# Moving VectorE's branch steps, the unit table and the transposing transfers in a two-layer attention-and-FFN kernel

**Profiler page.** The page is one execution under the profiler, slowest core; times in us unless marked ns, Lnnn a source line. Parts: engine busy times, 40 slices in busy tenths (PEclk is TensorE's granted clock), DMA queues, the critical chain, the costliest instruction groups (busy, mean ns, idle before and its releaser), DMA issues. The chain is left out here.

```text
span 1450.5 us, 18546 instructions
## 1 busy us (share of the span) xinstructions
PE 1229.5 (85%) x5737; PEld 579.8 (40%) x5738; DVE 724.1 (50%) x1173; ACT 468.5 (32%) x616; POOL 221.5 (15%) x238
## 2 busy tenths in 40 slices
PE   1279799899998979989713299999999999999995
PEld 0034344444544424535313144444444444444442
DVE  7865887969679579697674122212122212212211
ACT  2335457465564554655331011111111111111110
POOL 0000000000000200003021512222232232232232
PEclk9999999999999989999855599999999999999998
DMA  6033486776845957558786386877989887944343
GB/s 258 29 116 106 141 271 194 225 240 203 290 160 170 148 173 257 188 182 228 222 177 200 75 193 148 161 183 134 162 191 196 143 197 141 193 91 90 72 78 54
DMA packets 241020, 242.29 MB, mean 167 GB/s; under 512 B 149840, under 2 KB 154192, under 8 KB 237840
## 3 DMA queue, kind: packets, MB, share of 16 engines
q1 hardware_dynamic: 97632, 167.72, 38.7%
q10 hardware_dynamic: 130368, 51.65, 20.0%
q0 software_dynamic: 12960, 22.15, 8.0%
HBM read 138.68 MB, written 69.65 MB: 144 GB/s over the span
## 5 line engine op out<-in xcount | busy, mean ns | idle before, releaser
L1148 PE MATMUL PS<-weights,xs 128*128 x1872 | 411.5, 380 | 29.6 <-DMA xs<-X 29.6
L1071 PE MATMUL PS<-xs,weights 128*128 128x512 f16 x1536 | 358.6, 390 | 27.5 <-DVE sg L901 16.2
L1148 PEld LDWEIGHTS PS<-weights,xs 128*128 128x128 f16 x1872 | 183.5, 98 | 251.3 <-issue 31.3
L1071 PEld LDWEIGHTS PS<-xs,weights 128*128 128x128 f16 x1536 | 152.3, 100 | 221.9 <-DVE sg L901 24.2
L974 DVE SCALAR_TENSOR_TENSOR A<-A,PS 128x1024 f32<-128x1024 f32 x39 | 47.6, 1221 | 348.7 <-PE PS L1148 324.2
L1083 PE MATMUL PS<-weights,hs 128*128 128x512 f16 x768 | 178.8, 383 | 0.0
L665 ACT ACTIVATE A<-PS 128x1024 f32<-128x1024 f32 x39 | 39.9, 1023 | 312.7 <-PE PS L1148 216.4
L892 DVE SCALAR_TENSOR_TENSOR halves<-raw,halves 128x512 f16<-128x512 f32 x139 | 92.2, 686 | 49.0 <-ACT halves L523 48.9
L985 DVE TENSOR_SCALAR V<-PS,outl 128x512 f32<-128x512 f32 x39 | 29.3, 751 | 164.7 <-PE PS L1162 152.8
L1083 PEld LDWEIGHTS PS<-weights,hs 128*128 128x128 f16 x768 | 75.2, 99 | 88.1 <-issue 4.1
L407 POOL TENSOR_SCALAR rt<-mv 128x4 f32<-128x4 f32 x16 | 3.7, 229 | 695.9 <-DVE mv L719 695.9
(11 more groups left out here) (147 smaller groups left out, 1093.0 us busy)
## 6 DMA issues: line engine op xcount, KB each, us to landing
weights<-e SPq DMA_DIRECT2D x96, 512.0 KB
raw<-ew SPq DMA_DIRECT2D x139, 256.0 KB, 4.1
e<-halves SPq DMA_DIRECT2D x139, 256.0 KB, 3.9
X<-ew SPq DMA_DIRECT2D x53, 256.0 KB, 4.2
e<-X SPq DMA_DIRECT2D x53, 256.0 KB, 3.1
V<-ctx_cm ACTq DMA_DIRECT2D x7, 1024.0 KB, 6.2
X<-w ACTq DMA_DIRECT2D x4, 1024.0 KB, 5.3
out<-X ACTq DMA_DIRECT2D x4, 1024.0 KB
```

What stands on the lines that cost most here:

```text
L1071: ins = te.matmul(bank(bk), wj[:, j, w, a, c * P:(c + 1) * P], xs[:, g % 2, b, c, :], start=(k == 0 and c == 0), stop=(k == 2 and c == C - 1))
L1148: ins = te.matmul(bank(n), xTt[k][:, b, c, :], weights_of(off, 2 * I // NT * c + n, a), start=(c == 0 and m == 0), stop=(c == C - 1 and m ...
```

**Old kernel.**

- median of three runs: 1453.9 us
- profiled execution: time, span: 1452.16 us, 1450.5 us
- TensorE matmul busy: 1229.5 us, 85%
- VectorE, ScalarE, POOL busy: 724.1, 468.5, 221.5 us
- mean granted TensorE clock: 0.942
- up of chunk 0 starts; resid behind chunk 63 starts: 109.66 us; 719.29 us
- first expert matmul starts: 824.2 us

**Reference program.**

```
x = x + tanh(g_xattn[0]) * wkv(w, u, layernorm(x), ctx)                 # scan over time
x = x + tanh(g_ffn[0])   * ffn(layernorm(x))                            # D=512, H=2048, Hadamard in the middle
x = x + tanh(g_xattn[1]) * wkv(time_decay, time_first, layernorm(x), ctx)
x = x + tanh(g_ffn[1])   * moe(layernorm(x))                            # 8 experts, top 2, I=1024
```

**Modification.** Four things change.

1. VectorE gets steps at place 2 of a chunk: ahead of the units after the first and of `w_low`. `den`, `num`, `mix` and `newton2` move there from place 3. These are four chunks of each branch.
2. The table `UNITS` has new numbers, with the same sum. Chunks 12, 22, 23, 29, 31, 33, 42, 43, 51, 52 and 53 lose one each (most of them have `k0`, `k1` or `den`), and chunks 17, 26, 37, 46, 47, 50, 57 and 60 to 63 have five in place of four.
3. The transposing transfers count on two semaphores, one for tiles 0 and 1 and one for tiles 2 and 3. `k0` waits for the first, `k1` for the second.
4. SP issues them before it waits for the low half of their chunk's first unit (chunks 10, 20 and 40), not after it and its store.

```diff
-UNITS = [[3, 2, 2, 0, 3, 1, 3, 3, 3, 4, 2, 2, 4, 2, 4, 4],
+UNITS = [[3, 2, 2, 0, 3, 1, 3, 3, 3, 4, 2, 2, 3, 2, 4, 4],
...
-         ("kT1", 3, 1), ("e1", 3, 2), ("k1", 3, 3), ("ln", 4, 1), ("den", 4, 3), ("rec", 4, 3), ("num", 5, 3), ("mix", 6, 3),
-         ("yT0", 8, 0), ("add0", 8, 0), ("yT1", 8, 1), ("add1", 9, 0), ("r2", 9, 2), ("newton2", 9, 3), ("norm2", 10, 1),
+         ("kT1", 3, 1), ("e1", 3, 2), ("k1", 3, 3), ("ln", 4, 1), ("den", 4, 2), ("rec", 4, 3), ("num", 5, 2), ("mix", 6, 2),
+         ("yT0", 8, 0), ("add0", 8, 0), ("yT1", 8, 1), ("add1", 9, 0), ("r2", 9, 2), ("newton2", 9, 2), ("norm2", 10, 1),
...
+        xs_in = [sem(f"xs_in{n}") for n in range(2)]
...
-                                           xr[:, i, :, :].rearrange("p s d -> p (s d)")).then_inc(s["xs_in"], 16)
+                                           xr[:, i, :, :].rearrange("p s d -> p (s d)")).then_inc(xs_in[i // 2], 16)
...
             for u in range(NU):
+                if u in due:
+                    to_channels(due[u])
                 sp.wait_ge(s["unit_lo"], u + 1)
                 sp.dma_start(e16[u * P:(u + 1) * P, :].rearrange("p (s n) -> p s n", s=2), pairs[PLACES[u][0]]).then_inc(unit_out[PLACES[u][0]], 16)
-                if u in due:
-                    to_channels(due[u])
                 load_units(u)
...
                     if pres_before(b):
-                        ve.wait_ge(s["xs_in"], 16 * TILES * pres_before(b))
+                        ve.wait_ge(xs_in[0], 32 * pres_before(b))
                     scan(layer, SQ, E1, (0, 1))
                     bonus(layer, E1, SQ, (0, 1))
                 elif step == "k1":
                     ve.wait_ge(s["e1_done"], 2 * b + 2)
+                    if pres_before(b):
+                        ve.wait_ge(xs_in[1], 32 * pres_before(b))
                     link(ve.tensor_tensor(ch(V, 2, 2), ch(E1, 2, 2), ch(V, 2, 2), MUL))
...
                 if g >= 1 and j == 0:
                     resid(g - 1)
+                for step in steps_beside(g, j, 2):
+                    run(*step)
                 for u in units[1:]:
                     unit_low(u)
...
                     if j == 0 and g >= 1:
-                        te.wait_ge(s["xs_in"], 16 * TILES * g)
+                        te.wait_ge(xs_in[0], 32 * g)
+                        te.wait_ge(xs_in[1], 32 * g)
```

More of the change, by code:

```diff
@@ L234, in build @@
             v_in stats_done r0_done newton_done norm_done side_full e1_done scan_done den_done ln_done rec_done
-            y_done y2_done add_done xh_done xl_done kt_done raw_done xrh_done xrl_done xs_in
+            y_done y2_done add_done xh_done xl_done kt_done raw_done xrh_done xrl_done
             a_done b_done sil1_done hid_done hh_done hl_done down_done resid_done
```

**After the run.** Change in run time: -0.68%.

The changed kernel takes 1441.9 us (median of 8 runs, 1439.3 to 1446.7); beside it the kernel before took 1453.0. The ratio is 0.9932, 95% interval 0.9913 to 0.9951: 9.9 us faster, give or take 2.8. One run of the kernel before was slow, 1587.4 us; it counts in its median and not in the ratio, so the two medians lie 11.1 us apart and not 9.9. The forecast was 1448, in a range of 1439 to 1457. The profiled run has a span of 1439.9 us and a time of 1441.6, where before had 1450.5 and 1452.2. The mean granted clock is 0.942 in both.

The account below looks back on a forecast made before the run. VectorE was taken to set the pace from `k1` to `add0`, TensorE waiting in small pieces. 11.0 + 4.0 - 8.5 + 1.7 - 2.3 = 5.9 us less than 1452.2, 1446.3; plus 1.7 for the median, 1448; range 1439 to 1457.

Parts of the forecast that it names:

- 1. Transposes: At `k0` of ("post", 1): earlier issue and two semaphores for group 3's transposes gain 11.0 us, bounds 6.5 and 12.4.
- The rival that the transposes land with the scatter: At `k0` of ("post", 1): landing follows POOL's scatter, not the issue; gain 6.5, not 11.0, time 1452.5; chance 22%.
- 2. The order gives nothing at `add0`: Each branch: steps ahead of low halves gain nothing at `add0`; the `yT0` wait moves to `yT1`, about 3 us.
- 3. Earlier `add0`: Between `k1` and `add0`: fewer low halves, 0.63 us each, and filled `w_low` waits gain 4.0 us, bounds 1 and 5.8.
- 4. The clock: Behind `yT1`: half clock after waits of about 3 us costs 1.7 us in five branches, -8.5, bounds 0 and -10.2.
- 5. Chunks 29 and 30: Chunk 29 loses its last, late-loaded unit, so TensorE's 1.80 us wait at chunk 30 goes: 1.7 us gained, bounds 0 and 1.8.
- 6. Chunks 60 to 63: Extra units behind late loads in chunks 60 and 61 delay the gate's `rank`: -2.3 us, `rank` waiting 4 to 8 us.
- that the clock holds: Behind the six `yT1`: waits cost only their length, none or one followed by half speed; time 1441; chance 18%.
- late loads: In ("post", 1) a high half waits over 5 us for its load, 7 of 11.0 us lost, time 1457.3; chance 13%.

Follow-up runs that it names:

- the twelve matmuls in front of the wait: Changed kernel plus 12 zero-adding matmuls before the `yT1` wait in five branches, all but ("pre", 2): 1438.3 us, ratio 0.9895 to the kernel before.
- the rows of the twelve matmuls: Changed kernel plus 12 unused matmuls at each of the six `yT1`, standing behind the wait for `add0`: 1459.3 us, ratio 1.0003 to the kernel before.

**Why the prediction came out as it did.**

The forecast had 5.9 us less than the profiled run before, and it was 10.6. The largest term was right, and so was the mechanism against it; what was missing is gain in small places. Everything but the transposes was forecast as a loss of 5.1 us and measured as one of 0.9, give or take 2.3. The time came out in the range because the transposes are most of it.

**1. Transposes: right.** 11.0 forecast, 11.3 measured alone, 11.8 from `kT1` to `up`. Of the working one step was off: with the old place the second tile landed 7.0 us ahead of the fourth, not 5.0. That the interval around them gained 9.0 us, just what 11.0 - 0.3 - 1.7 gives, is partly luck: 11.8 came and 2.8 went. The rival that the transposes land with the scatter was half true: they do (11 to 13 us), and it doesn't matter.

**2. The order gives nothing at `add0`: right.** `yT0` waits nowhere, `yT1` 2.7 to 4.9 us in each branch. The order alone costs 11.7 us, where 2.1 - 8.5 = -6.4 was forecast, and in the company of the other parts 2.9 to 5.3 by the times.

**3. Earlier `add0`: mostly right, with one term mis-sized.** ("pre", 1) was to gain 2.1 and gained 2.4. ("pre", 2) was to gain 0.6 and lose a slow clock, 1.7: -1.1, as measured. ("post", 0) was to lose 0.3 with its fifth unit in chunk 26, and lost 2.3, though its interval had no slow clock. The timelines of ScalarE and VectorE there:

```profile
361.69 0.63 ACT L524 ACTIVATE halves<-raw 128x512 f16<-128x512 f32 x1 [2.53 <-DMA raw<-ew]
```

```profile
362.35 0.69 DVE L895 SCALAR_TENSOR_TENSOR halves<-raw,halves 128x512 f16<-128x512 f32 x1 [2.46 <-ACT halves L524]
362.96 1.28 DVE L739 SCALAR_TENSOR_TENSOR X<-PS,sc,X 128x1024 f32<-128x1024 f32 x1
```

The low half stands 2.46 us just ahead of `add0`, not 0.9. The place and the chain were as I put them. SP issued the load at 356.64, some 0.6 us later than forecast, since its issue before took 1.19 us and not 0.43, and ScalarE had it 5.0 us later, not 4.1. With the units alone, where `mix` frees no slot late, the same interval gains 0.6. The interval up to the `yT1` of ("post", 2) gained 1.8, but 1.7 of that is a clock term that I left out.

**4. The clock: right.** Five of six, 1.7 us each, as the twelve matmuls in front of the wait show by themselves. The Trainium skill's rule (TensorE: Matmul & The Clock Gate, "What's actually happening"), that work lifts the throttle, agrees: zeros times data, which change no result, kept the clock. What I left out is the clock elsewhere. Near 400 us the stretch at half clock is half as long, and the one at 592 us is gone (granted 0.58 from 591 to 595, and 1.00 in the kernel after at the same work), each worth 1.7. The one at 687 us stayed, now at 674, and behind `rank` half clock lasts twice as long, for 1.7 less. Before, then after:

```profile
687.00:691.00 4.00, 4.00 (x12) 0.57 0.98 185
704.00:708.00 4.00, 3.54 (x17) 0.57 0.67 228
```

```profile
674.00:678.00 4.00, 4.00 (x13) 0.57 1.04 288
691.00:695.00 4.00, 2.82 (x15) 0.56 0.82 315
695.00:699.00 4.00, 4.00 (x13) 0.58 0.94 281
```

TensorE did not wait before the stretches at 592 and 687, nor before those at 398 and 674 in the kernel after. What it did ahead of each was the gate's 32 matmuls of 128x8.

**5. Chunks 29 and 30: the mechanism right, the size too small.** 1.7 forecast. The interval gained 4.6 with a slow clock in it; the units alone gained 6.0. I had priced the 1.80 at `xT1` and not what stands right behind it: the 0.89 in front of the gate's matmuls, the 0.74 at the next branch's silu (no wait is there now), and part of the half clock there. This is most of what the forecast lacked.

**6. Chunks 60 to 63: wrong.** -2.3 forecast, with `rank` waiting 4 to 8 us; it waits 3.34. The interval down to it lost 1.7 us, no more than the half clock behind `yT1` costs. I took each extra high half to wait 1.7 us for its own load. Four units behind late loads waited 2.6 us in all, so these loads were under way together. Yet `rank` is where later gains go: 4.9 us with the units alone, 6.3 without the order, 8.8 with `yT1` later.

Of the rivals, that the clock holds is refuted, and late loads did not take over. In ("post", 1) the longest wait of VectorE for a high half is 3.86 us, just ahead of `k0`. In the run with the scatter held back it is 2.40; the difference is an exp of ScalarE that begins 1.48 us late, for no load and for a reason that the profile doesn't tell. It reaches TensorE as the 1.12 us at `sg` shown first. With the transposes alone a late load costs 1.70 there.

The other rule that I weighed, the Trainium skill's (DMA: Bandwidth & Descriptors, "Queues, rings and completion order") that engines take turns between queue rows, agrees with 11 to 20 us landings in either place beside the scatter, and 3.3 to 4.7 without it. How the turns were shared out here no run shows.

**What to carry to other kernels.**

When a transfer is late, look for who else uses the queues in that moment: holding back the scatter, which nobody waits for here, gave at least as much as hurrying the transposes (15.1 and 11.3 us less). Here merging two short waits of TensorE into one of about 3 us lost nothing by the waits and 1.7 us by the clock, in five branches of six; putting the waiting step behind the next group of matmuls took away most of the waits and, behind them, the half clock. And when a wait goes, price the ones right behind it too, with the clock.

**What the runs showed of the hardware.**

Beside POOL's scatter the four transposes took 11 to 20 us to land and up to 10.4 us to issue; without it 3.3 to 4.7 and 5.5. The two together move next to nothing: 8 GB/s from 492 to 495 us.

Half clock behind one of these waits cost 1.7 us, by the rows of the twelve matmuls 1.69. Whether it comes is not a matter of the wait's length alone: 2.69 us were followed by it in the kernel after, 3.27 were not, and in the kernel with the order alone 3.27 at the same place were. Nor does it take a wait: four stretches came with none, each behind 32 matmuls of 128x8, and a fifth such group (577.24 us in the kernel after) was followed by full speed.
